# First attention: value projection in f32r parts for four pairs of heads at once, values in a ring of 20 key tiles

**Profile.** One profiled execution on the slowest core, in us unless ns is written; L12 is line 12 of the kernel. 1 busy time (PEld: TensorE's weight loads), 2 busy tenths in 40 slices (PEclk: granted clock), 3 DMA queues, 4 the chain that ended last, 5 costly groups with the idle time before them and its releaser, 6 DMA issues. The chain is left out here.

```text
span 2641.6 us, 45073 instructions
## 1 busy us (share of the span) xinstructions
PE 2442.4 (92%) x16936; PEld 1569.3 (59%) x16936; DVE 2043.8 (77%) x3236; ACT 1748.4 (66%) x2743; POOL 1222.7 (46%) x711
## 2 busy tenths in 40 slices
PE   6999999999999999999999974998799999999997
PEld 5766666666666666676666642665444444444444
DVE  5778878888788788888788767777877787777772
ACT  5666766767667667766666641665177777777774
POOL 0577577576686585586585684221400111111000
PEclk8999999999999999999999996999599999999998
DMA  2000000000000000000000000000100000000000
GB/s 85 13 1 27 13 1 27 13 1 27 14 26 1 13 27 1 13 27 1 1 27 1 1 27 16 1 0 22 68 1 27 27 4 24 27 27 1 1 1 26
DMA packets 25650, 43.85 MB, mean 17 GB/s; under 512 B 3176, under 2 KB 22000, under 8 KB 23408
## 3 DMA queue, kind: packets, MB, share of 16 engines
q1 hardware_dynamic: 25456, 41.22, 4.5%
HBM read 26.53 MB, written 14.68 MB: 16 GB/s over the span
## 5 line engine op out<-in xcount | busy, mean ns | idle before, releaser
L1805 DVE TENSOR_REDUCE ca_mxc<-ca_ring 128x1 f32<-128x402 f32 x1024 | 532.2, 570 | 134.0 <-PE ca_ring L1641 119.0
L648 DVE TENSOR_TENSOR mxk<-S,mxk 128x512 f32<-128x512 f32 (+1 forms) x704 | 485.3, 689 | 90.1 <-ACT SP L540 37.1
L540 ACT COPY SP<-S 128x512 f32<-128x512 f32 (+1 forms) x832 | 465.8, 590 | 73.0 <-PE S L356 40.3
L547 ACT ACTIVATE SP<-SP 128x1024 f32<-128x1024 f32 (+1 forms) x448 | 453.6, 1013 | 77.9 <-DVE SP L660 77.9
L295 POOL TENSOR_TENSOR acc<-SP 128x2048 f32<-128x2048 f32 x64 | 294.2, 4596 | 442.2 <-ACT SP L547 442.2
L1739 ACT ACTIVATE ca_pT<-ca_st 128x1024 f32<-128x1024 f32 (+1 forms) x416 | 421.0, 1025 | 108.6 <-PE ca_st L1655 105.7
L660 DVE TENSOR_TENSOR SP<-SP,pM 128x1024 f32<-128x1024 f32 (+1 forms) x448 | 489.6, 1135 | 0.7 <-PE pM L413 0.7
L396 PE MATMUL pO<-SP,V 128*64 128x256 f32 (+1 forms) x3328 | 416.6, 388 | 14.1 <-DVE OA L668 14.1
L354 PE MATMUL S<-qh,cTh 128*128 128x512 f32 (+1 forms) x832 | 355.4, 427 | 23.9 <-DVE mxk L648 20.6
L356 PE MATMUL S<-qh,cTl 128*128 128x512 f32 (+1 forms) x832 | 329.2, 396 | 0.0
L355 PE MATMUL S<-ql,cTh 128*128 128x512 f32 (+1 forms) x832 | 328.0, 394 | 0.0
(11 more groups left out here) (233 smaller groups left out, 3473.8 us busy)
## 6 DMA issues: line engine op xcount, KB each, us to landing
kv_scratch<-kv SPq DMA_DIRECT2D x8, 1664.0 KB, 5.4
ca_kvb<-kv_scratch SPq DMA_DIRECT2D x8, 1664.0 KB, 7.5
ctx_tok<-in_ctx SPq DMA_DIRECT2D x8, 768.0 KB
out<-xs SPq DMA_DIRECT2D x4, 256.0 KB, 2.3
SP<-in_L_xattn_wq SPq DMA_DIRECT2D x1, 512.0 KB, 3.8
SP<-in_L_xattn_wk SPq DMA_DIRECT2D x1, 512.0 KB, 5.2
wv_sb<-in_L_xattn_wv SPq DMA_DIRECT2D x1, 512.0 KB, 5.0
wo_sb<-in_L_xattn_wo SPq DMA_DIRECT2D x1, 512.0 KB, 5.3
```

The lines of the kernel that those rows point to most:

```text
L540: nc.scalar.copy(SP[0:w, n % NB, tile_slot(t), :], ring[(KT * n + t) % RING][0:w, :]).then_inc(s_ev, 1)
L547: nc.scalar.activation(tiles, tiles, ACT.Exp).then_inc(ex, 1)
L648: nc.vector.tensor_tensor(mxk[0:w, n % 2, :], bank[0:w, :], other, ALU.max).then_inc(mx, 1)
L1805: nc.vector.reduce_max(mxc[:, t % 2, qt, j, c:c + 1], bank(("M", t, m))[:, 0:CH], AX.X).then_inc(r_dve, 1)
```

**Timings so far.**

| | before |
|---|---|
| time, median of 3 (us) | 2643.41 (2642.86 to 2647.44) |
| the profiled execution's own time (us) | 2643.34 |
| its span (us) | 2641.6 |
| TensorE busy | 2442.4 us, 92% |
| VectorE busy | 2043.8 us, 77% |
| ScalarE busy | 1748.4 us, 66% |
| GpSimd busy | 1222.7 us, 46% |

**Reference program.**

```python
def _L0_xattn_ref(hidden_states, key_value_states, wq, wk, wv, wo, norm_w):
    ...
    normed = hidden_states * jax.lax.rsqrt(var + EPS) * norm_w
    ...
    q = split_heads(normed @ wq)
    k = split_heads(key_value_states @ wk)
    v = split_heads(key_value_states @ wv)
    scores = jnp.einsum('bhqd,bhkd->bhqk', q, k)
    attn = jax.nn.softmax(scores.astype(jnp.float32), axis=-1).astype(scores.dtype)
    ctx = jnp.einsum('bhqk,bhkd->bhqd', attn, v)
    ...
    attn_out = ctx @ wo
    return hidden_states + attn_out
# in layer 1, prepared during layer 0:
    k = (y @ ca_wk + ca_bk).reshape(Bx, Ly, H, HD)
    v = (y @ ca_wv + ca_bv).reshape(Bx, Ly, H, HD)
    k = _apply_rope(k, cos[:Ly], sin[:Ly])
```

**Modification.** The values are made for four pairs at once: for one key tile, 512 columns of wv, as three f32r products of high and low parts into pX, and copied to one of 20 slots of V. The tiles of the next four pairs are made one in a beat, in three beats of each pair (four in every fourth), each right behind the scores of its beat. wv and layer 1's weights are split into high and low parts once at the start; layer 1's keys and values also take three f32r products, and the fp32 context cT goes. mxk has one place and rot lies in acc. The next query's projection stands right behind the scores and the value tile of beat 1, and its copy and its low part come earlier on ScalarE and VectorE. On VectorE the subtractions 4 to 6 alternate with the maxima 8 and 9. Some waits follow from this.

```diff
...
+    VP = 4
+    VW = VP * P
+    NV = NP // VP
+    VR = 20
...
-        cT = sb("cT", [P, 2, LK + 1])
...
-        wv_sb = sb("wv_sb", [P, H0 * HD0])
+        wvh = sb("wvh", [P, H0 * HD0], F32R)
+        wvl = sb("wvl", [P, H0 * HD0], F32R)
...
-        mxk = sb("mxk", [P, 2, 2 * LQ])
+        mxk = sb("mxk", [P, 2 * LQ])
...
-        V = sb("V0", [P, 2, KT, P])
+        V = sb("V0", [P, VR, VW])
+        wv_sb, wkv = V[:, VR - 2:VR, :].rearrange("p a n -> p (a n)"), V[:, VR - 3, 0:2 * D]
...
-        wkv = sb("wkv", [P, 2 * D])
+        wkvh = sb("wkvh", [P, 2 * D], F32R)
+        wkvl = sb("wkvl", [P, 2 * D], F32R)
...
+        w_hi, w_split = sem("w_hi"), sem("w_split")
...
+        def value_tiles(n, beat):
+            m, i = (n + 2) // VP, (n + 2) % VP
+            if n == 0:
+                return [(0, kt) for kt in ((0, 1, 2), (), (3, 4, 5), (6, 7, 8))[beat]]
+            if m >= NV:
+                return []
+            if i == VP - 1:
+                return [(m, 9 + beat)]
+            return [] if beat == 1 else [(m, 3 * i + (0, None, 1, 2)[beat])]
...
+                    pool.wait_ge(psum_done, 5 * (n + 1))
                     key_turn(b)
+                    pool.wait_ge(kv_done, b + 1)
...
+            pe.wait_ge(w_split, 2)
...
             def scores(n, t):
...
             def make_q(n):
...
-                after(pe, v_ev, 4 * (n - 2) + 3)
+                after(pe, v_ev, made(n - 1, 1))
...
                 last.then_inc(q_mm, 1)
...
-            def make_v(n, g):
-                b, p = n // NP0, n % NP0
-                bank = pT if g == 3 else pX
-                if g == 0:
-                    pe.wait_ge(q_lo, min(n + 2, NP))
-                    after(pe, v_ev, 4 * n - 1)
-                elif g == 1:
-                    pe.wait_ge(v_ev, 4 * n + 1)
-                elif g == 2:
-                    pe.wait_ge(v_ev, 4 * n + 2)
-                else:
-                    pe.wait_ge(crossed, n + 1)
-                    pe.wait_ge(ct_lo, turned_by(n + 1))
-                for i, kt in enumerate(GROUPS[g]):
-                    w = width(kt)
-                    last = nc.tensor.matmul(bank[0:w, i * P:(i + 1) * P], cT[:, b % 2, kt * P:kt * P + w],
-                                            wv_sb[:, p * P:(p + 1) * P], start=True, stop=True)
-                last.then_inc(v_mm, 1)
+            def made(n, beat):
+                return sum(len(value_tiles(i, j)) for i in range(n + 1) for j in range(4) if i < n or j <= beat)
+            def make_v(n, beat):
+                for m, kt in value_tiles(n, beat):
+                    i = KT * m + kt
+                    after(pe, v_ev, i)
+                    pe.wait_ge(q_lo, min(n + (2 if beat >= 2 else 1), NP))
+                    if kt == 0:
+                        pe.wait_ge(ct_lo, (m * VP // NP0 + 1) * NG)
+                    b, w = m * VP // NP0 % 2, width(kt)
+                    k = slice(kt * P, kt * P + w)
+                    c = slice(m * VP % NP0 * P, m * VP % NP0 * P + VW)
+                    nc.tensor.matmul(pX[0:w, :], cTh[:, b, k], wvh[:, c], start=True, stop=False)
+                    nc.tensor.matmul(pX[0:w, :], cTh[:, b, k], wvl[:, c], start=False, stop=False)
+                    nc.tensor.matmul(pX[0:w, :], cTl[:, b, k], wvh[:, c], start=False, stop=True).then_inc(v_mm, 1)
...
             def values(n, j):
...
-                pe.wait_ge(v_ev, 4 * n + j + 1)
+                pe.wait_ge(v_ev, KT * (n // VP) + GROUPS[j][-1] + 1)
...
-                        last = nc.tensor.matmul(pO[h * HD0:(h + 1) * HD0, 0:LQ], V[0:w, n % 2, kt, h * HD0:(h + 1) * HD0],
+                        last = nc.tensor.matmul(pO[h * HD0:(h + 1) * HD0, 0:LQ], V[0:w, (KT * (n // VP) + kt) % VR, n % VP * P + h * HD0:n % VP * P + (h + 1) * HD0],
...
                 last.then_inc(pv, 1)
...
                 last.then_inc(turn_mm, 1)
...
             def spread_maxima(n):
...
-                pe.wait_ge(v_ev, min(4 * (n + 2), 4 * NP))
+                after(pe, ct_lo, turned_by(n + 2))
...
             def layer1_kv(n, i):
...
-                pe.wait_ge(v_ev, 4 * n)
+                pe.wait_ge(crossed, n)
+                pe.wait_ge(ct_lo, turned_by(n))
...
-                    last = nc.tensor.matmul(pT[0:w, m * 2 * D:(m + 1) * 2 * D], cT[:, b % 2, kt * P:kt * P + w],
-                                            wkv[:], start=True, stop=True)
+                    k = slice(kt * P, kt * P + w)
+                    to = pT[0:w, m * 2 * D:(m + 1) * 2 * D]
+                    nc.tensor.matmul(to, cTh[:, b % 2, k], wkvh[:], start=True, stop=False)
+                    nc.tensor.matmul(to, cTh[:, b % 2, k], wkvl[:], start=False, stop=False)
+                    last = nc.tensor.matmul(to, cTl[:, b % 2, k], wkvh[:], start=False, stop=True)
                 last.then_inc(kv_mm, 1)
...
                         scores(n, t)
+                    make_v(n, 0)
...
                     spread_maxima(n - 1)
...
                     context_turn(b + 1, CTX_AT[p], pT)
...
                     values(n - 2, 2)
-                if prev:
-                    make_v(n - 1, 2)
...
                         scores(n, t)
+                    make_v(n, 1)
+                if n + 1 < NP:
+                    make_q(n + 1)
...
                     values(n - 2, 3)
                     denominators(n - 2)
-                if n + 1 < NP:
-                    make_q(n + 1)
-                if prev:
-                    make_v(n - 1, 3)
...
                         scores(n, t)
+                    make_v(n, 2)
...
                     values(n - 1, 0)
-                if now:
-                    make_v(n, 0)
-                    if p in KV_THIRD:
-                        layer1_kv(n, KV_THIRD[p])
+                if now and p in KV_THIRD:
+                    layer1_kv(n, KV_THIRD[p])
...
                     scores(n, KT - 1)
+                    make_v(n, 3)
...
                     project(n - 2)
...
                     values(n - 1, 1)
...
-                    make_v(n, 1)
...
                     turn_maxima(n)
...
-            def v_copy(n, g):
-                act.wait_ge(v_mm, 4 * n + g + 1)
-                after(act, pv, 4 * (n - 2) + g + 1)
-                w, m = width(GROUPS[g][-1]), len(GROUPS[g])
-                bank = pT if g == 3 else pX
-                nc.scalar.copy(V[0:w, n % 2, GROUPS[g][0]:GROUPS[g][-1] + 1, :],
-                               bank[0:w, 0:m * P].rearrange("p (n e) -> p n e", n=m)).then_inc(v_ev, 1)
+            def v_copy(n, beat):
+                for m, kt in value_tiles(n, beat):
+                    i = KT * m + kt
+                    act.wait_ge(v_mm, i + 1)
+                    if i >= VR:
+                        before, kb = (i - VR) // KT, (i - VR) % KT
+                        act.wait_ge(pv, 4 * (VP * before + VP - 1) + kb // TG + 1)
+                    w = width(kt)
+                    nc.scalar.copy(V[0:w, i % VR, :], pX[0:w, :]).then_inc(v_ev, 1)
...
             def context_copy(b, g, bank):
...
-                nc.scalar.copy(cT[:, b % 2, cols], bank[:, 0:m]).then_inc(ct_ev, 1)
...
             def kv_copy(b, i):
...
+            act.wait_ge(w_in, 8 * 16)
+            nc.scalar.copy(wvh[:], wv_sb).then_inc(w_hi, 1)
+            nc.scalar.copy(wkvh[:], wkv).then_inc(w_hi, 1)
...
                         score_copy(n, t)
+                    v_copy(n, 0)
...
-                    v_copy(n - 1, 2)
                     exps(n - 1, 0)
...
                     score_copy(n, 4)
...
                     score_copy(n, 6)
                     score_copy(n, 7)
-                if prev:
-                    exps(n - 1, 2)
+                    v_copy(n, 1)
...
-                    v_copy(n - 1, 3)
+                    exps(n - 1, 2)
                     exps(n - 1, 3)
...
                     kv_copy(b, KV_SECOND[p])
...
                     score_copy(n, 10)
                     score_copy(n, 11)
+                    v_copy(n, 2)
...
                     exps(n - 1, 5)
...
-                    v_copy(n, 0)
...
                         kv_copy(b, KV_THIRD[p])
                     score_copy(n, KT - 1)
+                    v_copy(n, 3)
...
                     exps(n - 1, 6)
-                if now:
-                    v_copy(n, 1)
...
             def cross(n):
...
+            for i, (raw, high, low) in enumerate(((wv_sb, wvh, wvl), (wkv, wkvh, wkvl))):
+                dve.wait_ge(w_hi, i + 1)
+                nc.vector.tensor_tensor(low[:], raw, high[:].bitcast(F32), ALU.subtract).then_inc(w_split, 1)
...
                     subtract(n - 1, 3)
...
                     maxima(n, [5, 6, 7])
+                if n + 1 < NP:
+                    q_low(n + 1)
...
                     weigh(n - 2)
-                if n + 1 < NP:
-                    q_low(n + 1)
...
-                    for i in range(4, 7):
-                        subtract(n - 1, i)
+                    subtract(n - 1, 4)
...
```

(28 more changed lines are left out.)

**Effect.** New time over old: 0.9747, so faster.

The kernel after takes 2577.36 us (2576.12 to 2580.54), the one before 2644.13 us when timed beside it: a ratio of 0.9747, 95% interval 0.9731 to 0.9764, about 67 us less. 2575 us was predicted.

A forecast was written before the change was run, and what follows sets the result against it. TensorE was to set the first attention's pace, with VectorE binding near 22.5 us a pair. Savings of 1.55 us less 0.25, taken as 22.7 us a pair, gave 70 us less, plus 2 at the start: 2575 us, between 2540 and 2605.

The forecast's parts named there:

- the pairs were to give 70 us: First attention: 64 pairs each 1.1 us shorter, down to 22.7 us a pair, 70 us less.
- TensorE sets the pace, so what leaves its queue leaves the time: First attention: TensorE, busy 137.49 of 145 us, sets the pace of 23.8 us a pair.
- Sum of TensorE's terms: First attention: savings of about 1.55 us a pair on TensorE, with 0.25 us given back at pX.
- 0.6 us a pair for the cheaper projection: TensorE's value projection: f32r triples replace fp32 products, from about 3.0 to 2.4 us a pair.
- waits of 0.6 and 0.37 us go: TensorE, per pair: layer 1's wait for pT's value copy (0.6 us) goes, the scores' for the maxima (0.37 us) mostly.
- 0.25 us given back at pX: Every fourth pair: the query product waits 1 us for a value tile's copy from pX, 0.25 us a pair.
- VectorE binds near 22.5 us a pair: VectorE, first attention: 19.4 us of work plus 3.1 us idle at the pair's boundary, only part of which can shrink.
- some 2 us at the start, for splitting the weights: Kernel start: splitting the weights into high and low parts adds some 2 us.
- The way to a slower kernel: ScalarE returns pX late for 3.25 value tiles, net 1.7 us a pair, about 2750 us; chance of slower 0.05.

**Why the prediction was right, and which of its terms were not.**

The kernel took 2577 us where 2575 were forecast, 67 us less than before. The mechanism held in the main: the value projection became cheaper on TensorE, and both waits that were to go went. Two terms were wrong by 12 to 13 us each, with opposite signs: the pairs were to give 70 us and gave 82, the start was to cost 2 us and cost 15. That the total came within 2 us is luck.

**Main cause.** A pair of heads became 1.30 us shorter (23.91 to 22.62 us, 63 intervals, 82 us), and the start of the stage became 15.4 us longer. Most of the 82 us come from placing and order; the f32r arithmetic of the value tiles is the smaller part. With each value tile put back to one fp32 product, all else kept, the kernel took 2593 us, 16 us more, and a pair 22.80 us. So about 12 us of the 82 belong to these f32r products (most of the other 4 us lies, in the profiled executions, behind the stage, where the two kernels are the same), and about 70 us remain without them. Those come with the new placing and order: value tiles for four pairs at once, one behind the scores of a beat and away from pT, and VectorE's and ScalarE's new order.

In the middle of the stage TensorE's own time fell by 0.90 us a pair and its named waits by 0.38 us. In the kernel with fp32 tiles the trace shows, against the kernel before, 0.68 us less of named waits a pair, 0.30 us less for the score products, 0.21 us less for the projection, which was still fp32 but in products of 512 columns, and 0.12 us more for all else. The score products gained where a run of them begins and ends. From before to after, the first product of each run went from 1.33 to 1.19 us a pair and the last from 1.19 to 1.03, counted to the next start without the named waits, while the 31 between took 7.17 us in both. Layer 1's products brought nothing by their f32r arithmetic: they hold TensorE 0.66 us a pair after and 0.60 before.

**Step: TensorE sets the pace, so what leaves its queue leaves the time.** This held by some four fifths for waits in the kernel before: laying layer 1's products ahead of the query product and of the last value tile took 0.32 us of waits from a pair in the middle of the stage and 0.25 us from its length, and the kernel took 2626 us, 17 us less. It held only by about two fifths after the change: with one of the three products left out of each value tile, 0.65 us of work went and the pair shortened by 0.28 us; with fp32 tiles, 0.51 us came and the pair grew by 0.22 us. The rest was exchanged with waits. With the product left out these were some 0.14 us for pX, 0.11 for VectorE's weighing, 0.08 for GpSimd's sums and 0.05 for layer 1's copies.

**Sum of TensorE's terms.** The terms gave 1.55 - 0.25 = 1.30 us a pair, and the forecast took only 1.1 of it, from 23.8 to 22.7 us, having named VectorE's limit and without a sum for the rest. The measured 1.30 equals the terms mainly by cancellation: the shorter ends of the score runs (0.31 us) and a cheaper projection than forecast (0.12 us) were not foreseen, and neither was a wait of 0.43 us at pX. A further part of the 12 us is the starting figure, since 1000 / 42 = 23.8 us stood for the measured mean of 23.91.

**Term: 0.6 us a pair for the cheaper projection.** As TensorE's own time this was 0.72 us (3.23 to 2.51), of which 0.51 us is the f32r arithmetic and 0.21 us the wider products. As part of the result the f32r share was mis-sized: it shortened a pair by 0.19 us, 12 us in all, and not by the 32 us that 0.51 us would make.

**Term: waits of 0.6 and 0.37 us go.** Both went. Layer 1's wait for the value copy in pT, 25.3 us in 1000, is absent. The scores' wait for the maxima went because of VectorE's new order: with the old order of subtractions and maxima alone put back it was 35.8 us in 44 pairs, 0.8 us a pair, and the kernel took 2592 us, 14 us more.

**Term: 0.25 us given back at pX,** the PSUM bank that value tiles and query products share. The query product waits 11.0 us in 44 pairs, 0.25 us, as forecast. A second wait was not foreseen: 18.7 us, 0.43 us a pair, ahead of the value tile that is made last in a pair, in beat 3. ScalarE's timeline in the kernel after shows why:

```profile
829.52 1.06 ACT L567 ACTIVATE SP<-SP 128x1024 f32<-128x1024 f32 x1 [1.90 <-DVE SP L682]
830.48 1.06 ACT L560 COPY SP<-S 128x512 f32<-128x512 f32 x2
831.42 0.60 ACT L577 COPY V<-pX 128x512 f32<-128x512 f32 x1
```

and TensorE's at the same moment:

```profile
832.07 0.51 PE L402 MATMUL pX<-wvh,cTh 128*128 128x512 f32 x1 [0.47 <-ACT V L577]
```

The value tile in pX was made at 828.02 us, but its copy stands in ScalarE's queue behind an exponential that waited 1.90 us for VectorE's subtraction, and so TensorE's next value tile starts at 832.07. All 29 of these waits between 400 and 1400 us have this form, with an exponential that had waited 1.76 to 2.45 us. TensorE's row names ScalarE; what holds ScalarE is VectorE. With the copy placed ahead of that exponential the wait for pX went, a wait of 0.38 us a pair for VectorE's last work ahead of the turning appeared, and the kernel gained 8 us.

**Step: VectorE binds near 22.5 us a pair,** from 19.4 us of work and 3.1 us of idle time at the pair's boundary. The lengths came near it: 22.62 us in the kernel after, 22.50 with that copy ahead, 22.34 with one product left out. As a floor the sum did not hold, for the last of these lies below it. VectorE is busy 19.4 us a pair before and 19.2 after in the middle of the stage, and its idle time at the boundary fell from 3.1 to (59.2 + 58.0) / 44 = 2.7 us. Its idle time ahead of the other maxima, which the sum took to be able to vanish without saying so, fell from 57.5 / 42 = 1.37 to 29.0 / 44 = 0.66 us; before and after:

```profile
L648 DVE TENSOR_TENSOR mxk<-S,mxk 128x512 f32<-128x512 f32 (+1 forms) x459 | 316.4, 689 | 57.5 <-ACT SP L540 23.5
L670 DVE TENSOR_TENSOR mxk<-S,mxk 128x512 f32<-128x512 f32 (+1 forms) x488 | 335.3, 687 | 29.0 <-ACT SP L560 1.6 <-DVE mxk L670 0.9
```

That TensorE's savings run into VectorE is shown for the wait at pX above, and not for the other waits.

**Term: some 2 us at the start, for splitting the weights.** It was 15.4 us, the largest error. The first score product came 5.7 us later, before and after:

```profile
36.32 0.50 PE L354 MATMUL S<-qh,cTh 128*128 128x512 f32 x1 [3.28 <-DVE ql L634]
42.01 0.50 PE L375 MATMUL S<-qh,cTh 128*128 128x512 f32 x1 [1.40 <-DVE ql L656]
```

Splitting the weights stood ahead of all context tiles, and TensorE waited 5.04 us for it. Behind that wait its granted clock was low, here the kernel before and then the kernel after, each while TensorE makes the same thirteen transposes and the query product:

```profile
30.50:33.10 2.60, 2.48 (x17) 2.05 (x17) 0.21 (x1) 2.59 (x4) 0.00 (x0) 1.00 0.00 0
35.80:40.00 4.20, 4.11 (x17) 3.85 (x17) 2.04 (x4) 1.87 (x4) 0.00 (x0) 0.50 0.00 1
```

In the kernel after 0.50 of full speed was granted from 35.8 to 40 us, the lower level of 1.2 GHz, and the transposes took 2.90 us; in the kernel before it was 1.00, and they took 1.56 us. The remaining 9.7 us lie in the first pair, which makes nine value tiles through one bank: six of them start after a wait of 0.68 us, 4.1 us in all, for the copy of the tile before, and the rest is the work of the tiles and the short steps between them. The forecast had priced neither the place of the split nor these nine tiles. With the split behind the context tiles and three banks for the nine tiles the first maxima came 12.9 us earlier and the kernel took 2565 us.

**The way to a slower kernel,** that ScalarE returns pX late for every value tile, 3.25 times a pair and 1 us each: the waits for pX sum to (18.7 + 11.0) / 44 = 0.68 us a pair, a fifth of that.

Open: how the 70 us split between the four-pair tiles, the free pT, the new orders and the context copy that ScalarE no longer makes. The single changes that were tried, VectorE's order (14 us, in the kernel after) and layer 1's earlier products (17 us, in the kernel before), were measured in different surroundings and can't be added.

**What to carry to other kernels.**

When several engines are close to binding, price a change by what the other engines leave of it. In the kernel before, a wait taken from TensorE came out by four fifths; in the kernel after, work taken from it by two fifths, the rest being paid back as waits. Whether the kind of saving or the room of the other engines makes the difference was not tried in one kernel. Putting the new arithmetic back alone showed how little of the gain was its own. A wait that names a copy may be caused by what stands ahead of that copy in its engine's queue, so look at that queue before adding banks. A change to the steady state also changes the first round: count its one-off tiles, each with the turnaround of its bank, and keep preparations off the path to the first product.

**What the runs showed of the hardware.**

One fp32 product of 512 columns holds TensorE 0.94 us (812.86 to 813.80), three f32r products of the same size 0.70 to 0.79 us (816.02 to 816.72 and 806.20 to 806.99): three parts in f32r are a gain of only about a fifth over one in fp32. Four fp32 products of 128 columns took 0.92 us (821.16 to 822.08), as much as one of 512; over a pair, with the steps to other kinds of products, the narrow ones held TensorE 3.23 us and the wide ones 3.02 us. After a wait of 5.04 us TensorE's thirteen transposes took 2.90 us at a granted clock of 0.50, and after a wait of 0.82 us, with the weights split later, 1.56 us at 1.00.
